# Products of the identity, read by nobody, in the idle places of TensorE, with new orders for all engines

## The edit

A new letter F in the order of TensorE stands for one product of `ident` by `ident` (128x128, f32). It is written into the first 128 columns of that bank of `psA` that stream A has free at this place, which the stream notes in `free_bank` around its yields. Nobody reads the product, it waits for nothing and signals nothing. The order of TensorE has 1027 F: 236 among its first 400 letters, 277 among the next 1000, 514 among the last 821. The other letters are as many as before (296 A, 136 B, 136 C, 624 D, 2 S). The orders of all engines were made anew.

```diff
@@ -45,46 +45,57 @@
 PE_ORDER = (
...
-    "ACBACBABACBBCCACAAAACACACACAAAABABAAAADAAADABAABAABABAABBABBBBAADDDCDDCDACDDCDACDDDDDDDDDDDDDDDADCAC"
...
+    "AFFAAASASAAAAAAFFFAAFFFAAFFFAAFFFAAFFFAAFFFAFFAFAFFFAFFAFAFFFAFFAFAFFFAFAFFFFAFFFFFFFFFFFFFFFFFFFAFF"
...
+    "ACAFFFAAFFAAFFFFFFFFFFFFFAFFAFFFFFFFFFFAFFFFFFFFFBAFFFFFDFFFFFAFABADFAFFFAFFFAFBABABFFFFFBFBFBABABBA"
+    "BADDDFFFFFFFFFCDDFDCDDFDFCDDDFCDDFFCDDDACDDADDDBCDDADBCDDABCDDDCDDACACABDDDADDDADDBCDDADDDDDDCDCADDF"
+    "ADCDCDDADDADDDDDADFFFFFFFADDADDFADDDADDFADAFFFFFFFFFFFDAFFAFADFFFFDFBAFFFABADFAFFFFAFAFFFAFDFABFFABF"
...
+    "FDFFDFDFDFFDFDFFDFDFDFFDFDFFDFFFCFFFFFFCFFFFFDDDFCDDDFFDFDFFFFDDFFFDFDFCDDFFCDDDDFFFCDDFDCDDFFFDDDFF"
...
+    "DFFDFFFFFFFFFFFDDDFFDFDFDFDFDFFFFDDFFFDFDFFDFDFFDFDDDFFFDFDDDFFFDFDDDFFFDFDDDFFFFDFDDDFFFDFDDDFFFDFD"
+    "FDFFFFFFFDFFFFFDFFFFD"
 )
...
             return prod[:, j % 2, :].rearrange("p (h d g) -> p h d g", d=HD1, g=NH1)
 
-        def pipeline(engine, order, streams, setup, chains=()):
+        free_bank = [None]
+
+        def pipeline(engine, order, streams, setup, chains=(), idle=None):
 
 
             def all_batches(n, stream):
@@ -438,7 +451,10 @@
             running = {name: all_batches(n, stream) for n, (name, stream) in enumerate(zip("ABCD", streams))}
             running["S"] = setup()
             for name in order:
-                next(running[name])
+                if name == "F":
+                    idle()
+                else:
+                    next(running[name])
             for name, steps in running.items():
                 assert next(steps, "done") == "done", name
 
@@ -1307,7 +1323,9 @@
                 if later(b):
                     pe.wait_ge(ln_mv[0].sem, ln_mv[0].at(b, 0))
                 turn(bank4(psA, 0), xsA).then_inc(hT_ps[0].sem, 1)
-                yield
+                free_bank[0] = 1
+                yield
+                free_bank[0] = None
                 pe.wait_ge(hT_done[0].sem, hT_done[0].at(b))
                 for j in range(NT):
                     last = mm(bank4(psA, 1)[:, j, :], tile_of(hTA, j), mats["L0_attn_Wk"][:, :])
@@ -1352,7 +1370,9 @@
                     for c in range(NT):
                         last = mm(bank4(psA, 1)[:, c, :], nLT[:, c, :], inv[:, c, :])
                     last.then_inc(p_ps.sem, 1)
-                    yield
+                    free_bank[0] = 0 if l > 1 else None
+                    yield
+                    free_bank[0] = None
                     pe.wait_ge(p_done.sem, p_done.at(b, l))
                     if l == 1:
                         pe.wait_ge(at_done.sem, at_done.at(b))
@@ -1375,9 +1395,11 @@
                         pe.wait_ge(state_done.sem, state_done.at(b, c))
                         mm_v = mm(psA[:, 0, 0:P], knT[:, c, :], state[:, c, :], start=False)
                     mm_v.then_inc(resid_ps.sem, 1)
+                    free_bank[0] = 1
                     yield
                     pe.wait_ge(resid_done.sem, resid_done.at(b, c + 1))
                     mm(psA[:, 1, 0:P], invT[:, c, :], resid[:, c, :]).then_inc(delta_ps.sem, 1)
+                    free_bank[0] = 0
                     yield
                     if c < NT - 1:
                         pe.wait_ge(delta_done.sem, delta_done.at(b, c + 1))
@@ -1582,7 +1609,11 @@
                     last = mm(bank4(psD, 0)[:, e, 0:m], tile_of(o_T[0:m, :], e), owT[0:m, 0:m])
                 last.then_inc(how_ps.sem, 1)
 
-            pipeline(pe, PE_ORDER, (stream_a, stream_b, stream_c, stream_d), turn_weights)
+            def idle():
+
+                mm(psA[:, free_bank[0], 0:P], ident[:, :], ident[:, :])
+
+            pipeline(pe, PE_ORDER, (stream_a, stream_b, stream_c, stream_d), turn_weights, idle=idle)
 
 
 def kernel(**inputs):...
```

More of the change, by code:

```diff
@@ L47 @@
 PE_ORDER = (
-    "AAAASASAAAAAAAAAAAAAAAAAAAAAAAAAAAAAAAAABABBABABAAAAAAAAAAAAAAAABAABAAAAAABAABABABABBBBBABAACCACCCCC"
-    "ACBACBABACBBCCACAAAACACACACAAAABABAAAADAAADABAABAABABAABBABBBBAADDDCDDCDACDDCDACDDDDDDDDDDDDDDDADCAC"
-    "DADCABDDCABDCDADBABCAACADCDDABDDDADDCACDDADDADDCDDACDADDADDDDADDADDADDADDADDDADDDDDDADAADAAADDAADABB"
-    "DABABABBABBBBBBDDDADDACDDCADDCDDCDDCADCDDDCDDDACDDDCDBADCBACDDDDDDDACABBCADDDBDDDCDDACDDADDADDADDDAD"
-    "DACDDCADDADDDADDDADDADDDDDDADDADDADAAADADABABADADABBBBABABBABBABDDDDDDDDDDDDCDACDDDCACBACADDCADDCDDD"
@@ L53 @@
[L53 to L57, removed]
@@ L58 @@
-    "DDDDDDDDDBDBDBBBBBBBBBBDDDDCDDCDDCDDCDDCDDDDDDDDDDDDDDDDDDDDCCDDDDCDDDDCDDDDCDDDDDDCDDDCDDDDDCDDDDCD"
-    "CDDDCDDDCDDDDDDDDDDDDDDDDDDDDDDDDDDDDDDDDDDDDDDDDDDDDDDDDDDDDDDDDDDDDDDDDDDDDDDDDDDDDDDDDDDDDD"
+    "AFFAAASASAAAAAAFFFAAFFFAAFFFAAFFFAAFFFAAFFFAFFAFAFFFAFFAFAFFFAFFAFAFFFAFAFFFFAFFFFFFFFFFFFFFFFFFFAFF"
+    "FFAAAFFFFFFFFFFFFFFFFFFFFFFFFFFFFFFFFFFFFFAFFFBABBABABAAAAAAAFFFAAFFFAAFFFAAFFFABABAAFFFAFFAFAFFABFA"
+    "FABABAFFFFABBAFABABBFFBBFFFFFFFAFFFFAACCACFFFFCFFFFCFFFFCFFFFCFFFFAFCACBABACBBABAACAACACAFFFACACAAFC"
@@ new lines @@
+    "ACAFFFAAFFAAFFFFFFFFFFFFFAFFAFFFFFFFFFFAFFFFFFFFFBAFFFFFDFFFFFAFABADFAFFFAFFFAFBABABFFFFFBFBFBABABBA"
+    "BADDDFFFFFFFFFCDDFDCDDFDFCDDDFCDDFFCDDDACDDADDDBCDDADBCDDABCDDDCDDACACABDDDADDDADDBCDDADDDDDDCDCADDF"
+    "ADCDCDDADDADDDDDADFFFFFFFADDADDFADDDADDFADAFFFFFFFFFFFDAFFAFADFFFFDFBAFFFABADFAFFFFAFAFFFAFDFABFFABF"
+    "BFFFFFFBFBFBABABBABADDDFFFFFFFFFCDDFDCDDFDFCDDDFCDDFDCDDDADBDACDDDACDDDABCDDDBCDCDDACAADDDCDDDADDABD"
+    "DBCDDADDDDDCACADDADCDCDDADDDADDFDDADDDADDFADDDADDFADAFFFDFFFFFFFFAFFAFADFAFFDFAFFFBFFFFBADFAFFFFAFAF"
@@ new lines @@
+    "FFAFDFABFFABFBFFFFFFBFBFBABABBABADDDFFFFFFFFFCDDFDCDDFDFCDDDFCDDFFCDDDACDDADDDBCDDADBCDDABCDDDCDDCAA"
+    "DDDCDDDADDBBCDDADDADDDDDCACDDDDCACADDDDDADDFADDDDDDADDFADDDDDADAAFFDADBBDAFFFAFFFAFAFFFAFDFABFAFFABA"
+    "FABAFABABBFFBFBFBABFFFFAACDDDCACDDDFCFFDFCDDDFCDFDFDFDFFDFDFFADDFDBDABDCDDDBDBDDADDADDDCCDDDDDCBDDDA"
+    "ADDDDCDDADDDCDDAADDDADDDDDDADACADDFADDDADDFADDCACDDADCDCAFDADAFFFFFFFFAFFFAFFFFFBFFFFBFAFFFAFFFFAFAF"
+    "FFAFDFFFFFAFADFABABABFFFFFBFBFBFABABBABAFDDDFFFFFFFFCDDFDCDDFDFCDDDFCDDFFCDDDACDDACDDDABCDDADBCDDBDC"
@@ new lines @@
+    "DDCDDCCDDDDDCDABBCDADCDDACDDADDADDDDADDDADFFFDFDDADDDDDADDFADDAFFDFADDDADDFADADABBADFFAFDFFFAFFFFFAD"
+    "BAFFFABADFABABFABBAFABABBBFFFFFFFFFFFFFAFFFFACCACDDDACDDDFCFDFFCDDFFFFCDDFFFFFFCDDBDFFFCDDBBCDBDBDFD"
+    "FDFFDFDFDFFDFDFFDFDFDFFDFDFFDFFFCFFFFFFCFFFFFDDDFCDDDFFDFDFFFFDDFFFDFDFCDDFFCDDDDFFFCDDFDCDDFFFDDDFF"
+    "FDFDDDFFFFDFDFFFFDDFFFDFDDDFFFDFDFDFFFFFFFDFFFFFFFFDFFFFDFFFFFFFFFFFFFDFFFFFFFFFFBFFFDFBFFFFFFFFFFFF"
+    "FFFFFFFFFFFFFFFBFFFFBFBFFFFFBFBFBFBFBFBBFDDDFFFFDFFDFDFDFFDFDFFDFDFDFFDFDFFDFDFDFFFFFFFDFDFDFFDFDFCD"
@@ L60 @@
+    "DFFCDDDFCDFDFCDDDFCFFFFFCFDDDFFCDDDFFDFCDFFFDDFCDDFFFDFDCDDDDCDDDDCDDDDCDDDDCFFDFCDDCDDFFCDDDFFFDFDF"
+    "DFFFFFFFDFFFFFFFFFFFFDFFFFDFFFFFFFFFDFFFFFFFFFFFFFFDFFFFFFFFFFFFFFFFFFFFFFFFFFFFFFFFFFFFFFFFFFFFFFFF"
+    "FFFFFFFFFFFFFFFFFFFFFFFFFFFFFFDDDFFDFFDFDFFDFDFDFFDFDFFDFDFDFFDFDFFDFDFDFFDFDFFDFDFDFFDFDFFDFDFDFFDF"
+    "DFFDFFFFFFFFFFFDDDFFDFDFDFDFDFFFFDDFFFDFDFFDFDFFDFDDDFFFDFDDDFFFDFDDDFFFDFDDDFFFFDFDDDFFFDFDDDFFFDFD"
+    "FDFFFFFFFDFFFFFDFFFFD"
 )
 ACT_ORDER = (
-    "ASAAAAAAAAAAAAAAAAAAAAAAAAAAAABABABAAAABAAAABAAABABAABABABABBAAAAAABACCCCAABABABAAAABABAAAACACBBAACB"
@@ L63 @@
[L63 to L67, removed]
@@ L68 @@
-    "DDADABDCACCCABBBBDDDDDDDDBDDCDDDDDDDDCDDDDDDDDDDDDDDBDDDDCDDDDBDDCBDDBDDBDDBBBCCCCDDDDDDDDDDDDDDDDDD"
-    "DDDDDDDDDDDCDDDDDCDDDDDDDCDCDDDDDDDDDDDDDDDDDDDDDDDDDDDDDDDDDDDDDDDDDDDDDDDDD"
+    "ASAAAAAAAAAAAAAAAAAAAAAAAAAAAABABABAAAABAAAABAABABAABABABABBAAAAAAABACCCCAABABAAABAAAAAAABBACAACABAB"
+    "CACADBABDDBDADBABAAAAABCACACBCABAAABAAAAAADDDDDDADDDDDDDDDBDCDADDBDCDDDADDDDDDCADDBDDADDDDDADDBCDADB"
+    "ABADDBADDDADBABAAAABCACACBCABABAAAAAAAADDDDDDDDADDDDDDDDBDCABDDADCDDDDDDADDDCDDDBDADDDDDADDBDCADABBA"
@@ new lines @@
+    "DDBADDDADBABAAAABCACACBCABAAABAAAAADDDDDDADDDDDDADDDDBDCDDBDDCADDDDDADDCDDDDBDDADDDDDDBDACADBBADDBAD"
+    "DDBDABAAAAAABACCCCAABABABAAAADDDDDADDDADDDDADDADDBDDDADBDDDDDDDDADADDDDDADDBDDCADDBDCADCADBBACADBDDA"
+    "DBDABAAAAABCACACBCABAAAABADDDACADDDDDACDDABDDDDADDDDBDDCDDDDADDDDDDADDCBDDADDBDDADDDABDBABBADDBDDADD"
+    "AAAAABACCACCABBBDDDDDDDDBDDDDCDDDDBDDCDDDDDDDDDDDDCDDBDDDDDDDDDBDCDDBDDDDBBBBBCCCCDDDDDDDDDDDDDDDDDD"
+    "DDDDDDDDDDDCDDDDCDDDDDDDCDDCDDDDDDDDDDDDDDDDDDDDDDDDDDDDDDDDDDDDDDDDDDDDDDDDD"
@@ L70 @@
 )
 DVE_ORDER = (
[L72 to L76, removed]
@@ L77 @@
-    "CABABABBCADABADABAADABBBBBBABBABBABDDDDDDDDDDDDDDDDDDDCDDDDCDDCDDDCDDCDDAADACBCBBBBABABCABBABABABBBA"
-    "BADACBACADABCACABBABCABBBBBBBBDAACACCCCBBBDDDDDDDDDBBDDDDDDDDDDDDDDCDDDCDDDCDDDCDBBCBBCBCBBBCBDBBDBD"
-    "BBBBBBBBBBBDDDDDDDDCDDDDCDDDDDDDDDDDDDDDDDDDDCDCCCCCCCCCDCDDDDDDDDDDDDDDDDDDDDDDDDDDDDDDDDDDDDD"
+    "AASASSAAAAAAAAAAAAAAAAAAABBAABBBABBBABABABABABBBABABAAAAAABBBABABBBABBBBAACACCCCCAAABBBCABBCABCABBCA"
+    "BACBABCABBBABACABAAABDAABBABBBBBBABBABADDDDDDDDDDDCDDDCDDDDDCDDDCDDCDDADCADDCADDCDBDABCABBBCABCABBBC"
@@ new lines @@
```

(14 more changed lines are left out.)

## The program it belongs to

```python
x = _layernorm(x + _L0_attn_ref(x, ...))   # A: rmsnorm, q, k, v; EMA of v; delta rule over 512 steps; Wo; gated MLP
x = _layernorm(x + _L0_ffn_ref(x, ...))    # B: 16 heads of 8, attention over heads within a token; 8 experts mixed by a softmax
x = _layernorm(x + _L1_attn_ref(x, ...))   # C: gated linear attention with a state of 128 x 128; layer norm
x = _layernorm(x + _L1_ffn_ref(x, ...))    # D: 8 heads of 16, softmax attention over 512 tokens, widths 128, 64, 32, 16
```

```python
def step(S, inp):                                    # A, _delta_scan
    q_t, k_t, v_t, b_t = inp
    Sk = jnp.einsum('bij,bj->bi', S, k_t)
    S = S + b_t[:, None, None] * (v_t - Sk)[:, :, None] * k_t[:, None, :]
    o_t = jnp.einsum('bij,bj->bi', S, q_t)
    return (S, o_t)
...
attn = jnp.einsum('bhqd,bhkd->bhqk', q, k) * scale   # D
attn = jax.nn.softmax(attn, axis=-1)
attn_out = jnp.einsum('bhqk,bhkd->bhqd', attn, v)
```

## Where the time went without the edit

| | before |
|---|---|
| median of 3 runs | 1253.65 us (1251.04 to 1256.89) |
| the profiled execution, its time | 1255.61 us |
| the profiled execution, its span | 1253.9 us |
| mean granted clock of TensorE | 0.853 |
| busy: TensorE, VectorE, GpSimd, ScalarE | 965.0, 816.4, 594.1, 529.6 us |
| TensorE busy in 0 to 50, 100 to 150 and 1150 to 1200 us | 20.21, 27.58, 21.53 of 50 us |

### Its profile

The page is one execution under the profiler, slowest core; times in us unless marked ns, Lnnn a source line. Parts: engine busy times, 40 slices in busy tenths (PEclk is TensorE's granted clock), DMA queues, the critical chain, the costliest instruction groups (busy, mean ns, idle before and its releaser), DMA issues.

```text
span 1253.9 us, 15597 instructions
## 1 busy us (share of the span) xinstructions
PE 965.0 (77%) x5259; PEld 644.1 (51%) x5289; DVE 816.4 (65%) x1831; ACT 529.6 (42%) x1386; POOL 594.1 (47%) x669
## 2 busy tenths in 40 slices
PE   2765577579899888988898889888988787786385
PEld 1653464467475656565656557555574344443121
DVE  1311766894798489948994798678875875663050
ACT  2114125224547542654374346645635156236125
POOL 9002944863348633864296338653835555201200
PEclk9776699797899699978996899989988787779558
DMA  5000000004000130004000400050002200400500
GB/s 93 2 2 7 1 1 9 1 1 75 11 1 1 44 50 1 1 35 59 1 1 25 69 1 1 9 84 1 2 9 49 27 1 9 76 1 1 84 0 9
DMA packets 32320, 26.75 MB, mean 21 GB/s; under 512 B 5040, under 2 KB 30192, under 8 KB 32240
## 3 DMA queue, kind: packets, MB, share of 16 engines
q1 hardware_dynamic: 32240, 25.75, 11.6%
HBM read 17.35 MB, written 8.39 MB: 21 GB/s over the span
## 4 chain that ended last, share of the span: by engine, by line
PE 50%; DVE 24%; ACT 11%; issue 6%; POOL 5%; SPq 2%; DMA 2%; DVEq 0%; another core or an unknown queue 0%; ACTq 0%; POOLq 0%
PE psA L1277 20%; PE psD L1277 14%; PE psC L1277 8%; DVE neg_max L1237 6%; PE psB L1277 6%; ACT space_d L688 2%; DVE attn_tok L1101 2%; DVE score L1085 2%; DVE space_a L999 1%; ACT space_c L688 1%; DVE bn L983 1%; SPq L477 1%; DVE acc L1151 1%; ACT x L688 1%; DVE space_c L1187 1%
## 5 line engine op out<-in xcount | busy, mean ns | idle before, releaser
L603 POOL TENSOR_TENSOR prod<-qkv 128x512 f32<-128x512 f32 x128 | 165.0, 1323 | 96.8 <-DVE qkv L1078 90.8
L613 POOL TENSOR_TENSOR prod<-score,qkv 128x512 f32<-128x512 f32 x128 | 161.2, 1293 | 59.0 <-ACT score L688 58.9
L1237 DVE TENSOR_REDUCE neg_max<-psD 128x1 f32<-128x512 f32 x256 | 158.3, 680 | 34.1 <-PE psD L1277 33.9
L688 ACT ACTIVATE space_d<-psD 128x512 f32<-128x512 f32 x256 | 141.0, 596 | 51.3 <-PE psD L1277 39.7
L1277 PE MATMUL psD<-k_stack,q_stack 96*128 96x512 bf16 x256 | 107.9, 472 | 46.2 <-DMA k_stack<-parts 25.4
L550 POOL TENSOR_TENSOR var_eps<-mv,eps_ln 128x4 f32<-128x4 f32 x32 | 6.8, 213 | 262.3 <-DVE mv L988 262.3
L1277 PE MATMUL psC<-space_c 128*128 128x128 f32 x608 | 97.7, 304 | 35.7 <-DVE g_attnT L999 27.5
L1277 PEld LDWEIGHTS psC<-space_c 128*128 128x128 f32 x608 | 85.9, 212 | 56.5 <-DVE decay L1189 37.1
L1277 PE MATMUL psA<-space_a 128*128 128x128 f32 x576 | 85.0, 299 | 23.7 <-DVE space_a L999 20.6
L1277 PE MATMUL psD<-q_stack,k_stack 128*128 128x512 bf16 x226 | 79.6, 396 | 22.5 <-ACT space_d L688 15.8
L1277 PEld LDWEIGHTS psA<-space_a 128*128 128x128 f32 x576 | 77.5, 209 | 34.4 <-issue 17.6
(11 more groups left out here) (267 smaller groups left out, 2106.4 us busy)
## 6 DMA issues: line engine op xcount, KB each, us to landing
parts<-qk_part SPq DMA_DIRECT2D x16, 384.0 KB, 2.3
q_stack<-parts SPq DMA_DIRECT2D x48, 128.0 KB, 4.4
k_stack<-parts SPq DMA_DIRECT2D x48, 128.0 KB, 7.3
x_in<-in_L_attn_x SPq DMA_DIRECT2D x8, 256.0 KB, 3.4
out<-y SPq DMA_DIRECT2D x8, 256.0 KB, 2.3
experts<-in_L_ffn_We SPq DMA_DIRECT2D x1, 512.0 KB, 8.7
w_L_attn_Wq<-in_L_attn_Wq SPq DMA_DIRECT2D x2, 64.0 KB, 2.3
w_L_attn_Wk<-in_L_attn_Wk SPq DMA_DIRECT2D x2, 64.0 KB, 2.3
```

Source lines behind the costliest of these rows:

```text
L603: last = gp.tensor_tensor(prod_qk(j)[:, some], q[:, some], k[:, some], ALU.mult)
L613: last = gp.tensor_tensor(prod_pv(j)[:, some], p[:, some], v[:, some], ALU.mult)
L688: return nc.scalar.activation(out, in_, func, **more)
L1237: ve.tensor_reduce(neg_max[:, j, h:h + 1], bank(psD, n % 3), AX.X, ALU.max, negate=True).then_inc(max_done.sem, 1)
```

## Timing with the edit

The kernel now needs 4.4% less time.

| | before | after |
|---|---|---|
| median | 1255.17 us (4 runs) | 1198.49 us (1197.42 to 1199.99, 4 runs) |
| ratio | | 0.9556 (0.9536 to 0.9576) |
| span of the profiled execution | 1253.9 us | 1195.7 us |
| mean granted clock | 0.853 | 0.964 |
| time at the lower clock, 2 x (1 - clock) x span | 369 us | 86 us |

The account below looks back on a forecast made before the run. The prediction took TensorE to bound the kernel in the main, part of the time at its lower clock. It summed 1253.65 - 46 (higher clock) + 7 (late fillers) = 1215 us, with the new orders neutral and a range of 1175 to 1253.

Parts of the forecast that it names:

- TensorE bounds the kernel and a higher clock shortens it: Whole kernel: TensorE busy 965.0 of 1253.9 us, half of the chain; about 369 us pass at the lower clock level.
- Half of what a full clock could give, 46 us of 92: TensorE on the chain: a full clock everywhere would give back 92 us; half of that, 46 us, was taken.
- long waits stay partly empty: Loads before the first batch and score stage of the last stay partly empty, so only 46 of 92 us.
- A product costs 0.13 us at the upper level, all of them 133 us: Added products in TensorE's idle time: 0.13 us each, 133 us for 1027, 0.24 us each at the lower level; 289 us idle.
- The 277 products among letters 400 to 1400 of TensorE's order cost 7 us: Middle stretch, TensorE some 86% busy: a fifth of the 277 fillers on the chain at 0.13 us, 7 us lost.
- The new orders are neutral: Remade orders of the engines: taken as neutral, with no term in the sum.
- The rival to be feared: Clock doesn't rise, half the fillers stand ahead of free work: 65 us lost, near 1285 us; slower by over 0.5%: 0.12.

## Looking back

### Why the prediction was right, and which of its terms were not

The main cause of the measured outcome is TensorE's clock: products that nobody reads, put where the engine would have idled, raise the mean granted clock from 0.853 to 0.964, and the needed work on the chain runs faster. With the products taken out and all else of the change kept, the kernel took 1247.58 us at a clock of 0.848 instead of 1198.49 us. With the products kept in place and number but cut to one column, it took 1369.92 us at 0.807. The placement is the condition: the old orders of all engines with 1027 products, of which 493 stood ahead of steps without idle time, took 1308.91 us at 0.934; with 709 placed by idle time they took 1217.39 us at 0.943. (The number changed with the places; 690 in place of 1027 in the new orders changed nothing.)

The forecast was 1215 us in a range of 1175 to 1253; measured were 1198.49 us, from 1255.17. Step by step:

- TensorE bounds the kernel and a higher clock shortens it: right. The chain had half of its time on TensorE, and one dependent step of the state in stream A went from 3.56 to 2.66 us.
- Half of what a full clock could give, 46 us of 92: too little. The 92 us took half of the 369 us at the lower clock as time on the chain, and half of that as saved by the upper one; that again half of this would come true was a guess. The time at the lower clock went from 369 to 86 us, so 283 / 369 = 77% of it was removed. Reckoned as the 92 us were, that is worth 283 / 4 = 71 us; what the products gave, their own cost taken off, was 49.1 us. The reason given, that long waits stay partly empty, did not come true where it can be seen best: in the 20 us around the landing of the last sequence's keys TensorE was busy for 18.66 us at 1.00, where it had been busy for 11.14 us at 0.50. Yet the part from the last opening of D to the end became only 4.2 us shorter, and 42.3 of the 58.2 us between the two spans came from the middle. The Trainium skill ("TensorE: Matmul & The Clock Gate", Terms) puts the penalty of throttled time at about that time x (1 - K/N), with half of the pulses passed at the lower level. By it, as an estimate, 283 us fewer would be worth 141 us. The whole kernel gained 56.7 us, so here it doesn't carry over to the end; that TensorE was often idle or off the chain at the lower clock fits, as in the 11.14 of 20 us above.
- A product costs 0.13 us at the upper level, all of them 133 us: wrong, by reading the count of the chain as products when it counts instructions. A product in f32 is two: 1027 products are 2054 instructions, at the upper level 16.58 / 147 = 0.113 us each in a long run of them, so 0.23 us a product and 232 us in all. They fit all the same, into 289 us of idle time and what the faster clock freed. The row of that run, TensorE's timeline while the last keys (`k_stack`) are on their way:

```profile
1112.80 16.58 PE L1293 MATMUL psA<-ident 128*128 128x128 f32 x147
```

- The 277 products among letters 400 to 1400 of TensorE's order cost 7 us, since TensorE is some 86% busy there: wrong in sign. Without them the kernel took 1219.72 us, 21.2 us more. What they cost in place is less than what the clock gives back: from 250 to 800 us it was 0.92 without them and 0.97 with them.
- The new orders are neutral: nearly so alone, 5.1 us (ratio 0.9963, 0.9935 to 0.9990), but not beside the products. With some 700 products placed by measured idle time the new orders took 1198.01 us and the old ones 1217.39 us. What makes these 19.4 us, at nearly the same number of products, stays open.
- The rival to be feared, products too sparse for the clock and half of them ahead of ready work, at 1285 us, didn't come about in the change, yet each half of it is real: products of one column, which didn't lift the clock, made the kernel 122.3 us slower than none, and full ones among the old orders made it 56 us slower than the kernel before.

From run to run the gain divides into 5.1 us for the orders (1252.67 - 1247.58), 27.9 us for the 750 products outside the middle (1247.58 - 1219.72) and 21.2 us for the 277 in it (1219.72 - 1198.49). The forecast had nothing for the orders and 46 - 7 = 39 us for all products together, where 49.1 were measured, with those in the middle as a loss. So the direction and the cause were right by reasoning; that 39 us lie near 49.1 is in part luck, as a guessed factor of a half and a term of the wrong sign stand in the sum. The sum came out 16.5 us too high.

The 1027 products are more than is needed: 690, placed by idle time in the same orders, took 1198.01 us. The higher clock of the full number (0.964 for 0.945) brought no time; whether the further products take back what it gives was not separated.

### What to carry to other kernels

Where the profile shows TensorE on the chain and its granted clock low after idle stretches, unread products of full width in the idle places can pay: here 4.4%, a part of it in a stretch that is 87% busy without them. Place them by the idle time before each step in a trace, sized by the instructions that a product really makes, and look again at the order of the other work afterwards. Judge them by the end, not by the clock or the busy share: with 1027 products put among the old orders the clock was 0.934, and the kernel 4% slower than before with 0.853.

### What the runs showed of the hardware

- TensorE can be busy by its records for 20.00 of 20 us and be granted 0.50 throughout, with one-column products between its own (the 20 us from 80 us on); with products of 128 columns in the same places of the order it was granted 1.00 in its 20 us from 80 us on, while busy for 16.72 us. A sentence of the Trainium skill bears on it ("TensorE: Matmul & The Clock Gate", What's actually happening): "the default state is throttled, and activity releases the throttle." The run with full products agrees with it, at 1.00; the one-column run had the lower level although its records show the engine busy.
- A one-column product in f32 took 0.213 us an instruction at the lower level; the 128-column products of the stream beside it, eight instructions, step at 1.85 / 8 = 0.23 us (93.72 - 91.87). The weight load remains (busy for 20.00 of these 20 us), and cutting the columns to 1/128 saved less than a tenth.
- The same 38 added instructions, between the same products of the stream, took 4.41 us with 128 columns at 1.00 and 8.11 us with one column at 0.50.
